# Cross attention and a soft mixture of experts: transposes moved to DMAs, warm-up products, deeper rings and new orders

### Which function is being tuned?

```
x = x + xattn(layernorm(x), ctx)      # x 4 x 1024 x 256, ctx 4 x 77 x 256
    Sim = x@w1 + ctx@w2 + (x*w3)@ctx^T + b_sim;  A = softmax(Sim, over ctx)
    hat = A@ctx;  Batt = softmax(max(Sim, over ctx), over rows);  bar = Batt@x
    xattn = [x, hat, x*hat, x*bar] @ W_qv + b_qv
x = x + ffn(layernorm(x))             # phi 256 x 64 x 32, W 64 x 256 x 256, b 64 x 256
    logits   = x . phi                # 4 x 1024 x 64 x 32
    dispatch = softmax(logits, axis=batch)         # over the 4 batches
    combine  = softmax(logits, over all 2048 slots)
    slots = x^T dispatch;  y = slots @ W + b;  out = combine @ y
```

### What does the change do?

- The transposes of the second normalized rows (own rows, and six groups of differences) and of the own exponentials leave TensorE. The halves are cut in row order and moved by transposing DMAs on the SyncE queue; the own exponentials' DMAs take all slots of a tile at once. Their low halves are made by VectorE and GpSimd.
- Groups of eight 128-column products into an unused bank (`warm`) stand between TensorE's early work. `w_sim` is loaded as rows and transposed on TensorE.
- The first group of rows comes in four loads; the context's load follows it on SyncE.
- The attention's sums come from `accum_out` of ScalarE's exponential; the context row is added by one product of two rows in place of two of one.
- Slots run five steps behind, dispatch weights have a ring of three, the output products come eight steps later, and all engines' orders are new.

```diff
-LAG_SLOTS = 4
+LAG_SLOTS = 5
-AT_OUT = AT_Y_LOW + 1
+AT_OUT = (AT_Y + 11, AT_Y + 12, AT_Y + 13, AT_Y + 15)
-WOVEN = 8
+WOVEN = 16
+DISP_RING = 3
+STAGES = 4
+WARM_PASSES = 8
...
+                for i in range(GT if g == 0 else 1):
+                    part_of = slice(t0 + i, t0 + i + 1) if g == 0 else slice(t0, t0 + GT)
+                    sp.dma_start(xres_b[:, b, part_of], x_tiles[:, b, part_of]).then_inc(x_first[i] if g == 0 else x_in[g], 16)
+                if g == 0:
+                    sp.dma_start(hq, ctx_rows.rearrange("b j d -> j b d")).then_inc(hq_in, 16)
...
+            for half_ready, place in ((xn2_hi, HI), (xn2_lo, LO)):
+                sp.wait_ge(half_ready, 1)
+                sp.dma_start_transpose(ownt[:, place].rearrange("p t h m -> p (t h) m"),
+                                       xnh[:, place, 0:OWN].rearrange("p t d -> p (t d)")).then_inc(x1_in[0], 16)
+            for g in range(GB, G):
+                for half_ready, place in ((x1_hi, HI), (x1_lo, LO)):
+                    sp.wait_ge(half_ready, g - GB + 1)
+                    sp.dma_start_transpose(dxt[:, g, place].rearrange("p t h m -> p (t h) m"),
+                                           x1_cut[:, (g - GB) % STAGES, place]).then_inc(x1_in[g], 16)
...
+            def turn_own(t):
+                sp.wait_ge(own_hi_ready, OWN_PIECES * (t + 1))
+                sp.dma_start_transpose(eth[:, :, HI, t], own_halves[HI][t]).then_inc(own_hi_in, 16)
+                for k in range(OWN_PIECES):
+                    sp.wait_ge(own_lo_ready[k], t + 1)
+                sp.dma_start_transpose(eth[:, :, LO, t], own_halves[LO][t]).then_inc(own_lo_in, 16)
...
-                    last = act.activation(sims[:, i], sims[:, i], ACT.Exp, bias=neg_sim[:, t:t + 1])
+                    last = act.activation(sims[:, i], sims[:, i], ACT.Exp, bias=neg_sim[:, t:t + 1], accum_out=sim_sum[:, i:i + 1])
...
-                link(dve.tensor_reduce(sim_sum, sims, AX.X, ALU.add))
...
+            def warm(n):
+
+                pe.wait_ge(ident_set, 3)
+                for _ in range(WARM_PASSES):
+                    pe.matmul(warm_ps, ident_half, ident_half, start=True, stop=True)
...
             def context_row():
                 pe.wait_ge(hqt_ready, 1)
-                pe.wait_ge(small_in, 48)
+                pe.wait_ge(wsim_set, 1)
...
-                    for ws in (HI, LO):
-                        last = pe.matmul(o, ones_row, crowh[:, ws, b * J:b * J + J], start=False, stop=(ws == LO))
+                    last = pe.matmul(o, ones_rows, crow_halves[:, b * J:b * J + J], start=False, stop=True)
...
+                    for g in range(GB + mt // GT, G, GB):
+                        pe.wait_ge(x1_in[g], 32)
...
-            def turn_own(k):
-
-                pe.wait_ge(own_exp, OWN)
-                wait(pe, turn_lo, k)
-                wait(pe, y_biased, k // KT)
-                for t in range(OWN):
-                    last = pe.transpose(misc_ps[:, t * P:t * P + P], own_log[:, t, k * P:k * P + P], ident[:, :])
-                last.then_inc(turn_done, 1)
...
+                if c == 0 and t == 0:
+
+                    pe.wait_ge(own_hi_in, 16 * OWN)
+                    pe.wait_ge(own_lo_in, 16 * OWN)
+                    pe.wait_ge(own_copied, OWN * NP)
...
+            warm(0); warm(1); warm(2); warm(3); turn_context(); turn_wsim(); context_row(); warm(4); turn_x(0, 0)
+            turn_x(0, 1); warm(5); warm(6); warm(7); similarity(0); turn_x(1, 0); turn_x(1, 1); values(); turn_x(2, 1)
+            warm(8); similarity(1); turn_x(2, 0); turn_attn(0); turn_x(3, 1); warm(9); warm(10); spread_top(0)
+            warm(11); turn_x(3, 0); batch_row(0); similarity(2); turn_row(0); warm(12); turn_x(4, 1); warm(13)
+            warm(14); turn_x(4, 0); turn_attn(1); warm(15); hat(0, 1); hat(0, 0); similarity(3); turn_attn(2)
...
+            for turn in range(WOVEN, STEPS, MT):
+                differences_of(turn); differences_of(turn + 1); mix_outs(turn); slots_of(turn)
+                differences_of(turn + 2); slots_of(turn + 1); differences_of(turn + 3); differences_of(turn + 4)
+                mix_outs(turn + 1); slots_of(turn + 2); differences_of(turn + 5); slots_of(turn + 3)
+                slots_of(turn + 4); differences_of(turn + 6); differences_of(turn + 7); mix_outs(turn + 2)
+                experts_of(turn + 5); slots_of(turn + 5); mix_outs(turn + 4); slots_of(turn + 6); slots_of(turn + 7)
```

More of the change, by code:

```diff
@@ L228, in build @@
         small_in = sem("small_in")
+        wsim_in = sem("wsim_in")
+        wsim_turned = sem("wsim_turned")
+        wsim_set = sem("wsim_set")
         x_in = [sem(f"x_in{g}") for g in range(G)]
+        x_first = [sem(f"x_first{i}") for i in range(GT)]
         wqv_in = sem("wqv_in")
@@ L238, in build @@
         stats_ready, norm_ready = ([sem(f"{name}_{k + 1}") for k in range(2)] for name in ("stats_ready", "norm_ready"))
-        x_turned, x_hi, x_lo = (
-            [[sem(f"{name}_{k + 1}_{h}") for h in range(H)] for k in range(2)] for name in ("x_turned", "x_hi", "x_lo"))
+        x_turned, x_hi, x_lo = ([sem(f"{name}_{h}") for h in range(H)] for name in ("x_turned", "x_hi", "x_lo"))
+        x1_hi = sem("x1_hi")
+        x1_lo = sem("x1_lo")
+        x1_in = {g: sem(f"x1_in{g}") for g in (0, *range(GB, G))}
         xn1_ready = sem("xn1_ready")
@@ L313, in build @@
         slots_copied = sem("slots_copied")
-        turn_done = sem("turn_done")
-        turn_hi = sem("turn_hi")
-        turn_lo = sem("turn_lo")
+        own_hi_ready = sem("own_hi_ready")
+        own_lo_ready = [sem(f"own_lo_ready_{k}") for k in range(OWN_PIECES)]
+        own_hi_in = sem("own_hi_in")
+        own_lo_in = sem("own_lo_in")
         y_done = sem("y_done")
@@ L385, in _ @@
                     sp.dma_start(bias[S * q:S * q + S, c % 2], b_rows[c, q].partition_broadcast(S)).then_inc(bias_in[c % 2], 16)
+            turn_own(0)
+            load_experts(0)
+            for t in range(1, OWN):
+                turn_own(t)
+            for c in range(1, NC):
+                load_experts(c)
             for t in range(OWN):
@@ L480, in _ @@
[L480 to L487, removed]
+                    pool.tensor_tensor(dh[:, d % DISP_RING, LO], disp[:, d % DISP_RING], dh[:, d % DISP_RING, HI], ALU.subtract).then_inc(disp_lo, 1)
@@ new lines, in _ @@
+            root(0, 0); root(0, 1); root(0, 2); root(0, 3); root(0, 4); sum_x(0); root(0, 5); root(0, 6); root(0, 7)
+            gated_low(0); sum_x(1); phi_low(0); phi_low(1); gated_low(1); sum_x(2); root(1, 0); phi_low(2)
+            gated_low(2); phi_low(3); sum_x(3); root(1, 1); gated_low(3); sum_x(4); root(1, 2); gated_low(4); sum_x(5)
+            less(2); root(1, 3); gated_low(5); sum_x(6); less(3); gated_low(6); root(1, 4); sum_x(7); less(4)
+            root(1, 5); gated_low(7); less(5); root(1, 6); less(6); root(1, 7); less(7); sums(0); totals(0); sums(1)
@@ new lines, in _ @@
+            totals(1); own_low(0); sums(2); weights_low(2); totals(2); sums(3); sums(4); totals(3); totals(4); sums(5)
+            weights_low(3); weights_low(4); sums(6); totals(5); own_low(1); totals(6); weights_low(5); sums(7)
+            totals(7); weights_low(6); sums(8); weights_low(7); totals(8); own_low(2); sums(9); weights_low(8)
+            totals(9); sums(10); own_low(3); weights_low(9); sums(11); totals(10); totals(11); sums(12)
+            weights_low(10); totals(12); sums(13); weights_low(11); totals(13); weights_low(12); sums(14)
@@ new lines, in _ @@
+            weights_low(13); totals(14); sums(15); weights_low(14); totals(15); weights_low(15)
+            for turn in range(WOVEN, STEPS, MT):
+                sums(turn); sums(turn + 1); totals(turn); weights_low(turn); totals(turn + 1); sums(turn + 2)
+                weights_low(turn + 1); totals(turn + 2); sums(turn + 3); sums(turn + 4); weights_low(turn + 2)
+                weights_low(turn + 3); totals(turn + 3); totals(turn + 4); weights_low(turn + 4); sums(turn + 5)
+                totals(turn + 5); sums(turn + 6); weights_low(turn + 5); totals(turn + 6); sums(turn + 7)
+                totals(turn + 7); weights_low(turn + 6); weights_low(turn + 7)
@@ L489, in _ @@
+            weights_low(64); weights_low(65)
         @block.scalar
@@ L511, in norm_x1 @@
                 if g >= GB + 2:
-                    for h in range(H):
-                        act.wait_ge(x_turned[1][h], turn_index(g - 2) + 1)
+                    act.wait_ge(x1_lo, g - GB - 1)
                 to = xn2_own[:, g * GT:g * GT + GT] if g < GB else xn2_two[:, g % 2]
@@ L560, in x_high, with x1_high @@
             def x_high(g, h):
[L561 to L567, removed]
+                act.wait_ge(x_turned[h], g + 1)
+                act.activation(xth[:, HI, h, g * GT:g * GT + GT], tiles(turn_ps[h]), ACT.Copy).then_inc(x_hi[h], 1)
+            def x1_high(g):
+                act.wait_ge(xn2_less, g - GB + 1)
+                act.wait_ge(bar_used, GB)
```

(91 more changed lines are left out.)

250 lines of the change are left out of this document (118 added, 132 removed).

### Where does the old version spend its time?

How to read it: one execution, slowest core, us unless ns; L and a number is a source line. 1 busy time by engine, 2 the same in 40 slices (tenths; PEclk the granted TensorE clock), 3 DMA queues, 4 the chain that set the end, 5 groups by cost and what they waited for, 6 DMA issues and landing times.

```text
span 403.5 us, 8815 instructions; the slowest of 8 cores (398.7 to 403.5 us)
## 1 busy us (share of the span) xinstructions
PE 354.4 (88%) x3196; PEld 280.2 (69%) x3196; DVE 309.6 (77%) x544; ACT 283.1 (70%) x611; POOL 263.7 (65%) x293
## 2 busy tenths in 40 slices
PE   1665879989999999997999999999999999999864
PEld 1434567868867667576778778778778778787643
DVE  1787787898888566886988888697898888887923
ACT  2559765745554657999878878788788788788740
POOL 1383294356788644567688778778788787787840
PEclk9995699999999999999999999999999999999998
DMA  7992000000000001940007025052070070160001
GB/s 170 278 299 78 0 2 2 2 2 0 2 2 2 2 2 43 282 144 2 2 5 232 2 72 164 2 152 86 1 225 13 0 236 2 39 197 2 2 2 52
DMA packets 26837, 28.25 MB, mean 70 GB/s; under 512 B 1858, under 2 KB 26231, under 8 KB 26539
## 3 DMA queue, kind: packets, MB, share of 16 engines
q1 hardware_dynamic: 25546, 27.37, 23.0%
q10 hardware_dynamic: 1249, 0.32, 0.4%
HBM read 26.53 MB, written 0.52 MB: 67 GB/s over the span
## 4 chain that ended last, share of the span: by engine, by line
PE 38%; DVE 19%; ACT 16%; issue 13%; POOL 11%; DMA 2%; DVEq 0%; ACTq 0%; POOLq 0%
PE log_ps L1121 14%; PE out_ps L1170 6%; DVE r_at L873 5%; PE slot_ps L1138 4%; PE out_ps L1103 3%; DVE r_attn L857 3%; POOL r_gate L461 2%; POOL small L421 2%; POOL r_w L441 2%; ACT r_at L627 2%; ACT r_xn L502 2%; PE misc_ps L1149 2%; DVE r_own L899 2%; DMA r_w<-in_ctx 2%; ACT r_diff L649 2%
## 5 line engine op out<-in xcount | busy, mean ns | idle before, releaser
L1121 PE MATMUL log_ps<-r_phi,r_x 128*128 128x256 f16 x1152 | 135.8, 273 | 0.0
L1121 PEld LDWEIGHTS log_ps<-r_phi,r_x 128*128 128x128 f16 x1152 | 112.1, 98 | 16.9 <-issue 3.2
L461 POOL TENSOR_TENSOR r_gate<-r_at 128x512 f32<-128x512 f32 x64 | 81.3, 1271 | 52.3 <-ACT r_at L627 52.2
L857 DVE TENSOR_REDUCE r_attn<-log_ps 128x256 f32<-128x768 f32 x64 | 60.9, 952 | 30.0 <-PE log_ps L1121 29.5
L627 ACT ACTIVATE r_at<-r_at 128x768 f32<-128x768 f32 x64 | 53.7, 841 | 19.9 <-DVE r_at L873 19.7
L873 DVE SCALAR_TENSOR_TENSOR r_at<-r_attn,log_ps 128x768 f32<-128x768 f32 x64 | 60.4, 944 | 0.3
L1138 PE MATMUL slot_ps<-r_diff,r_own 128*128 128x256 f16 x384 | 52.3, 273 | 7.3 <-POOL r_diff L475 6.2
L865 DVE SCALAR_TENSOR_TENSOR r_ctx<-r_at,r_ctx 128x256 f32<-128x256 f32 x64 | 52.9, 828 | 7.2 <-ACT r_ctx L641 6.2
L475 POOL TENSOR_TENSOR r_diff<-r_diff 128x256 f16<-128x256 f32 x64 | 52.2, 817 | 3.2 <-ACT r_diff L649 3.2
L469 POOL TENSOR_TENSOR r_ctx<-r_gate 128x256 f32<-128x256 f32 x64 | 47.7, 745 | 1.4 <-DVE r_ctx L865 1.1
L1138 PEld LDWEIGHTS slot_ps<-r_diff,r_own 128*128 128x128 f16 x384 | 36.3, 98 | 15.5 <-POOL r_diff L475 10.5
(11 more groups left out here) (152 smaller groups left out, 624.1 us busy)
## 6 DMA issues: line engine op xcount, KB each, us to landing
r_w<-in_L_ffn_W SPq DMA_DIRECT2D x8, 2048.0 KB, 11.5
r_x<-in_x SPq DMA_DIRECT2D x8, 512.0 KB, 11.3
r_own<-in_L_ffn_phi SPq DMA_DIRECT2D x1, 2048.0 KB, 16.4
r_diff<-in_L_ffn_b SPq DMA_DIRECT2D x32, 64.0 KB, 7.0
r_w<-in_L_xattn_W_qv SPq DMA_DIRECT2D x1, 1024.0 KB, 13.7
out<-r_x SPq DMA_DIRECT2D x4, 128.0 KB, 1.8
r_w<-in_ctx ACTq DMA_DIRECT2D x1, 308.0 KB
r_w<-r_w SPq DMA_DIRECT2D x2, 154.0 KB
```

The lines of the kernel that those rows point to most:

```text
L461: pool.tensor_tensor(pair_sum[:, s % 2], e[:, 0:2], e[:, 2:4], ALU.add).then_inc(pair_ready, 1)
L857: dve.tensor_reduce(top[:, s % 2], diffs_ps[s % 2].rearrange("p b n -> p n b"), AX.X, ALU.max).then_inc(diff_top, 1)
L1121: last = pe.matmul(diffs_ps[s % 2][:, b - 1], dxt[:, g, xs, h, t], phh[:, ws, h, c * CW:c * CW + CW], start=(n == 0 and h == 0), stop=(n = ...
```

### How fast was the old version?

| | before |
|---|---|
| time, median of 3 runs | 406.29 us (405.67 to 410.9) |
| profiled execution, slowest core's span | 403.5 us |
| TensorE matmul busy | 354.4 us (88%) |
| VectorE busy | 309.6 us (77%) |
| ScalarE busy | 283.1 us (70%) |
| GpSimd busy | 263.7 us (65%) |
| from 200 to 250 us: TensorE, VectorE, ScalarE, GpSimd | 48.0, 42.7, 40.2, 39.9 us |
| difference products (L1121) | 1152, 135.8 us busy |
| one step on ScalarE: L617, L620, L627, L635, L641, L649 | 0.41, 0.42, 0.84, 0.41, 0.40, 0.40 us |
| expert weights, 2048 KB each, issue to landing | 11.5 us |

### Did it help?

Faster: a run takes 8.6% less time than it did.

The kernel takes 372.25 us (median of 4 runs, the lowest 371.36) after 406.36 us before: a ratio of 0.9139 with a 95% interval from 0.9084 to 0.9195, or 35 us less. Runs in which cores of one die are granted a lower clock (here the one at 389.13 us, with two cores near 0.91) are left out of every ratio in this document, though a median may hold one.

What follows compares the result with a forecast made beforehand. The prediction took TensorE to bound the kernel: 406.3 less 19.8 (transposes), 6 (long-stage waits), 5 (clock at the start), 2 (bias wait, first rows) and 1 (ones products, sums) gave 372.5 us; it expected 372, between 361 and 384.

Steps and rivals of the forecast that it cites:

- TensorE bounds the long stage: Long stage: TensorE, busy 48.0 of 50 us, is the limit; a chunk holds about 27.0 us of its work in 28.02.
- Transposes at 0.165 us: On TensorE: 120 transposes leave it at 0.165 us each, saving 19.8 us, nearly all where TensorE is the limit.
- Own exponentials' transposes, 10.6 us: Long stage: 64 transposes of the own exponentials leave TensorE at 0.165 us each, a price of 10.6 us.
- Rows' transposes, 9.2 us where TensorE was said to be the limit: Second normalized rows: 56 transposes leave TensorE at 0.165 us each, 9.2 us, nearly all where it is the limit.
- Waits of the long stage, 6 us: Long stage: longer producer-consumer distances and new orders take some 0.8 us of waiting from each of eight chunks, about 6 us.
- The start, 8 us for clock, bias wait, first rows and sums: Start: 5 us from added products keeping TensorE's clock up, 2 from bias wait and first rows, 1 from ones products and sums.
- ScalarE does not take over: Long stage: ScalarE's passes come to 23.2 us a chunk, still under TensorE's 25.7, so it should not become the limit.
- The other side, slow transposing DMAs: Before the differences: DMAs five times a plain copy's 1.4 us delay them 30 us, ending near 410 us; slower: chance 0.04.

### Why was the prediction right in its sum and wrong in its terms?

The forecast was 372 us (361 to 384), and 372.25 us was measured. Its parts erred both ways. Up to the first differences I had counted 8 us for the start and 48 transposes at 0.165 us, 15.9 us, and core 0 gained 12.4 us there. Behind them I had counted 72 transposes and 6 us of waits, 17.9 us, and 23.8 us came. An error of 3.5 us one way and one of 5.9 us the other nearly cancel: that the middle of the forecast was hit is luck. That the kernel would gain most of this from TensorE's waits and transposes in the long stage was right.

**The main cause** of the 35 us is that the long stage, which TensorE bounds, lost both TensorE's waits and its transposes of the own exponentials. A chunk of eight steps took 28.02 us before and takes 25.55 us after. Measured apart, the kernel before without its own exponentials' transposes has chunks of 26.99 us and is 11.7 us faster (ratio 0.9712). The kernel after with the plain order of stages in place of the new orders has chunks of 26.98 us and is 13.7 us slower. So the new orders are worth 1.43 us a chunk and the transposes 1.03 us, together the 2.47 us that a chunk became shorter, 19.8 us over eight chunks of the 36.2 us that core 0 gained. The longer distances, the third dispatch buffer and the later outputs, under the plain order, bring nothing in the period: it is 26.98 us with them, and 26.99 us without them in the kernel before less its transposes. Whether the new orders would work without them was not tried.

**TensorE bounds the long stage: right.** The kernel after, with 56 idle transposes of 128 x 128 put back into its steps, has chunks of 26.43 us in place of 25.55, 0.88 us more for eight transposes, and takes 5.5 us longer.

**Transposes at 0.165 us: mis-sized.** I had divided the 0.66 us that the chain of waits shows for four of them. That figure contains the end of the last one, which the next product overlaps; from start to start four take 0.43 us, 0.109 us each. So 120 transposes hold TensorE for 13.1 us, not 19.8. The Trainium skill, "TensorE: Matmul & The Clock Gate", section "Wait — 56ns, not 53.3ns?", puts a warm product's step at its columns through 2.4 GHz plus about 2.5 ns; for 256 columns of 16 bits that is an estimate of 109.2 ns. The trace agrees: 36 such products fill 3.93 us, 109.2 ns each, and the transposes step alike.

**Own exponentials' transposes, 10.6 us: right in size, in part for another reason.** Taking them out of the kernel before gave 11.7 us. TensorE's own time is 7.0 us of it. On core 0, 3.0 us came from the stretch behind the last differences. Of these 1.7 us are the last 24 output products, which took 4.46 us at a granted clock of 0.66 before and 2.79 us at 1.00 without the transposes. The prediction had no such term, and why the clock stayed up is open; the other 1.3 us are what the last transposes and their cuts by ScalarE and VectorE can have had.

**Rows' transposes, 9.2 us where TensorE was said to be the limit: wrong.** Putting 56 idle transposes back between the last similarity and the first differences cost 4.0 us, and the first differences start 3.1 us later on core 0. From 104 to 137 us the chain that ends last runs through GpSimd and ScalarE. This is one group of rows there, core 0 of the kernel after, start us, us, what:

```profile
112.09 2.37 POOL r_diff L467
114.54 1.09 POOL small L455
115.71 0.24 POOL small L456
116.02 1.05 POOL small L459
117.14 0.21 POOL small L460
117.44 0.16 ACT r_diff L551
117.68 0.26 issue
117.94 1.58 ACT r_diff L551 x3
119.59 2.36 POOL r_diff L467
```

A subtraction of 2.4 us, the inverse root in four small steps, and a normalization: 7.5 us a group, from 112.09 to 119.59, with no piece of TensorE's in it. TensorE waited 5.1 us in this stretch, and the transposes put back filled 3.2 us of that. Between the last similarity and the first differences the change gained 1.3 us in all (from 11.1 to 12.4 us on core 0), though 40 of the 56 transposes had stood there; eight groups of own logits in place of seven, 1.3 us more work, stand there now.

**Waits of the long stage, 6 us: too small.** I had counted 27.0 us of work and 1.0 us of waits in a chunk. With transposes at 0.109 us and experts at 1.87 us from start to start the work is 26.4 us, so there were 1.6 us of waits. The price that made the transposes too dear made the waits too cheap, which is part of why the sum survived. The new orders took nearly all of the waits: 1.43 us a chunk, 11.4 us over eight. They also shortened the end, where TensorE waits 4.0 us for GpSimd's low halves with the plain order and 0.2 us with the new ones.

**The start, 8 us for clock, bias wait, first rows and sums: too small, and its mechanism was half seen.** The last product of the similarities starts 11.1 us earlier on core 0, with only 8 of the transposes ahead of it. Moving the context's value products (6.8 us in 32-bit form) back ahead of the first similarity costs 5.4 us, and the granted clock from 30 to 40 us falls to 0.54, as before the change. Leaving out the 128 added products costs 6.1 us: 1.7 us in the median of the cores, the rest because in each run one core has a lower mean clock (0.946 to 0.949) and sets the time. In the profiled run this core was at half clock from 20 to 40 us and took 376.5 us, where the others took 365.4 to 371.1. The two kernels showed that the value products were moved; the prediction priced the products that were added and not the call that was moved. The wait for the value bias, of which it counted 2 us, is gone: the context row's products start at 10.9 us on core 0 in place of 14.3. What this, the first rows in pieces and the sums (1 us) are worth at the end was not measured apart.

These costs are not a sum: 11.7, 13.7, 5.4, 6.1 and 4.0 us, taken one by one, add up to 40.9 us, more than the 35 us that the change brought, so they hide in each other in part.

**ScalarE does not take over: right.** From 250 to 300 us it is busy 42.35 us of 50 on the slowest core, and in the steady chunks TensorE does not wait for it.

**The other side, slow transposing DMAs: fell.** Had they taken 7 us each, the differences were to start 30 us late and the kernel to end near 410 us. Its figures do not give that: twelve times 7 us is 84 us, and 30 us on top of 372 is 402. In the trace the high or low half of a group of rows, 256 KB, lands after 3.2 us, that of a tile of exponentials, 512 KB, after 4.4 us, and no instruction is listed that waited for them. The Trainium skill, "VectorE: DVE Perf Modes", section "The three transpose paths", has 1309 ns for one 16-bit block of 128 x 128 on this path; eight of them would be 10.5 us, an estimate. Here eight blocks in one DMA land in 3.2 us and sixteen in 4.4, 0.15 us for each further block, so a large one is far cheaper than the sum of its blocks.

### What carries over to other kernels?

When an engine is near its limit, take each piece of its work from start to start in a stretch without waits; a duration that ends in a wait contains the last product's modelled end, and makes work look dear and waits cheap. Two kernels with the same instructions can differ by 1.4 us in a 27 us period by the order of calls alone, so a change of order has to be priced by all the waits of a period, and a moved call by what it stood in front of. On eight cores the slowest one is measured: look for the core that falls to half clock, not for the mean.

### What did the runs show of the hardware that was not expected?

- A transpose of 128 x 128 float32 steps at 0.109 us, the step of a product of 256 16-bit columns, and half of what a product of 512 16-bit columns takes (1.30 us for six, 0.216 us each).
- With the added products left out, a single core of eight held a granted clock of 0.50 for 20 us, beginning while its neighbours ran at 0.89 to 1.00, in the same program. It was busy 7.1 us in the ten before, as they were (6.75 to 7.64 us).
- With the value products ahead of the first similarity, TensorE was busy 6.2 to 7.0 us from 20 to 30 us on all eight cores, and seven of them fell to between 0.50 and 0.59 in the next ten (the eighth to 0.66), in spite of the added products.
- Before the change the last 24 output products ran at a granted clock of 0.66 on core 0 and took 4.46 us on seven of the eight cores (2.80 us on the eighth), right behind a wait of 2.2 us. Without the own exponentials' transposes, behind the same wait, they took 2.79 or 2.80 us on all eight.
